# Local attention as a written-out pipeline of seven stages, with a new order of work on every engine

**Profile.** The page is one execution under the profiler, slowest core; times in us unless marked ns, Lnnn a source line. Parts: engine busy times, 40 slices in busy tenths (PEclk is TensorE's granted clock), DMA queues, the critical chain, the costliest instruction groups (busy, mean ns, idle before and its releaser), DMA issues. The chain is left out here.

```text
span 2403.8 us, 43534 instructions
## 1 busy us (share of the span) xinstructions
PE 2169.8 (90%) x16033; PEld 1786.3 (74%) x16033; DVE 1778.7 (74%) x3023; ACT 1659.3 (69%) x4087; POOL 1016.5 (42%) x702
## 2 busy tenths in 40 slices
PE   5799999999999999999999758988887988888877
PEld 2599999999999999999999716766663566666634
DVE  3777777777787777777777568778775587777855
ACT  2477777777777777777777527888883378888832
POOL 3344444444444444444444334344441044444410
PEclk9799999999999999999999879899997998999978
DMA  5000001000011000110001121011110011011100
GB/s 171 19 17 14 15 19 27 17 15 14 14 25 25 13 19 15 25 22 16 14 14 26 21 92 28 22 26 25 23 26 5 1 27 26 22 26 23 25 5 35
DMA packets 97270, 60.81 MB, mean 25 GB/s; under 512 B 71426, under 2 KB 80044, under 8 KB 96564
## 3 DMA queue, kind: packets, MB, share of 16 engines
q1 hardware_dynamic: 97140, 59.08, 10.3%
HBM read 34.16 MB, written 6.55 MB: 17 GB/s over the span
## 5 line engine op out<-in xcount | busy, mean ns | idle before, releaser
L788 DVE TENSOR_TENSOR plA<-turned,phA 128x512 fp32r<-128x512 f32 (+3 forms) x512 | 285.1, 583 | 244.1 <-ACT phA L698 242.8
L684 ACT ACTIVATE p32A<-scA,nm 128x896 f32<-128x896 f32 (+3 forms) x257 | 245.7, 956 | 223.4 <-DVE nm L775 222.6
L846 POOL TENSOR_TENSOR qh<-qf,zero 128x512 fp32r<-128x512 f32 x130 | 135.3, 1041 | 610.5 <-DVE qf L748 610.5
L1337 POOL TENSOR_TENSOR pb_l<-pb_l,rs_l 128x512 f32<-128x512 f32 x128 | 157.5, 1230 | 377.0 <-DVE rs_l L1285 377.0
L698 ACT ACTIVATE phA<-turned 128x512 fp32r<-128x512 f32 (+3 forms) x512 | 251.3, 517 | 70.5 <-PE turned L538 70.5
L775 DVE TENSOR_REDUCE nm<-scA 128x1 f32<-128x896 f32 (+3 forms) x257 | 261.1, 1016 | 9.2 <-PE scA L526 9.2
L538 PE MATMUL turned<-ident,p32A 128*128 128x128 f32 x1664 | 243.9, 275 | 0.0
L1167 ACT ACTIVATE pb_l<-s_ps_l,nm_l,r_l 128x128 f32<-128x128 f32 x512 | 226.9, 459 | 0.0
L550 PE MATMUL po<-phA,vhl 128*128 128x256 f32 (+1 forms) x902 | 220.8, 283 | 0.0
L551 PE MATMUL po<-plA,vhl 128*128 128x256 f32 (+1 forms) x902 | 213.6, 282 | 0.0
L538 PEld LDWEIGHTS turned<-ident,p32A 128*128 128x128 f32 x1664 | 181.4, 141 | 16.9 <-issue 16.9
(11 more groups left out here) (216 smaller groups left out, 6370.7 us busy)
## 6 DMA issues: line engine op xcount, KB each, us to landing
vs_l<-v_l SPq DMA_DIRECT2D x140, 128.0 KB, 2.3
rb<-denominators SPq DMA_DIRECT2D x64, 256.0 KB, 4.1
split_weights<-whl SPq DMA_DIRECT2D x2, 2048.0 KB, 7.0
wts<-split_weights SPq DMA_DIRECT2D x10, 384.0 KB, 4.1
X<-in_xT_dram SPq DMA_DIRECT2D x1, 2048.0 KB
tab_of<-in_rot_dram SPq DMA_DIRECT2D x2, 1024.0 KB
out_dram<-X SPq DMA_DIRECT2D x4, 512.0 KB
w<-in_qkv_dram SPq DMA_DIRECT2D x1, 1536.0 KB, 7.3
```

The costliest lines, as they stand in the source:

```text
L684: act.activation(p32[s][u % 2][:, 0:w], sc[s][:, 0:w], ACT.Exp, bias=nm[:, s, u % 2:u % 2 + 1], accum_out=den[:, e, t:t + 1]).then_inc(exp ...
L788: dve.tensor_tensor(half_block(pl, t, j0, j1), src, half_block(ph, t, j0, j1).bitcast(F32), ALU.subtract).then_inc(pl_ready, 1)
```

**Old kernel.**

| | before |
|---|---|
| median of 3 runs | 2406.57 us (2406.15 to 2411.63) |
| the profiled execution's own time | 2405.91 us |
| its span | 2403.8 us |
| TensorE matmul busy | 2169.8 us (90%) |
| VectorE busy | 1778.7 us (74%) |
| ScalarE busy | 1659.3 us (69%) |
| GpSimd busy | 1016.5 us (42%) |
| mean granted TensorE clock | 0.954 |

**Reference program.**

```python
def local_attention(q, k, v):                 # windows of 64; each sees itself and the one before
    bq = q.reshape(b, h, w, WINDOW, d) * QK_SCALE
    bk, bv = (look_around(bk), look_around(bv))
    sim = jnp.einsum('bhwid,bhwjd->bhwij', bq, bk)
    mask = (i < j) | (i > j + WINDOW) | (j == -1)
    attn = jax.nn.softmax(jnp.where(mask, -big, sim), axis=-1)
    return jnp.einsum('bhwij,bhwjd->bhwid', attn, bv)

def _layer(x, wqkv, qs, ksc, wo, lg, lb, w1, b1, w2, b2):
    q, k, v = split(shift_token(x) @ wqkv)    # to heads
    q = l2norm(q) * qs
    k = l2norm(k) * ksc
    q, k = rotary_xpos(q, k)
    o = local_attention(q, k, v)
    x = x + o @ wo
    ...                                       # layer norm and gated MLP
```

**Change tried.** The loops over 8 turns of four tiles are replaced by a Python loop that writes out 39 rounds, i = -5 to 33; in a round, every engine does its steps for tiles i-1 to i+5, and a step whose tile does not exist is left out. Offsets and tables are constants in place of register values. The work that wrapped around is no longer done. Every step has its own waits, also those that the old order implied. The order in a round is new on each engine. The exponentials of the even heads are now those of tile i+1 and those of the odd heads those of tile i. SyncE moves v once it is copied and the outputs that read the old values are done, in place of waiting for the copy of the outputs.

```diff
-    NIT = NT // X
     NP = LH // 2
     HALO = WIN
+    ROUNDS = range(-5, NT + 2)
...
-        def zoff(it, x):
-            k = x // X
-            turn = (it + (NIT + k)) & (NIT - 1) if k else it
-            return (turn >> 1) * ZW + (turn & 1) * (X * P) + P * (x % X)
...
+        def zoff(t):
+            return (t // TILES) * ZW + P * (t % TILES)
...
-            sp.wait_ge(ready, 2)
-            for x in range(3):
-                sp.wait_ge(v_copied, x + 1)
-                shift_v(x)
-            with sp.Fori(0, NIT) as it:
-                for x in range(X):
-                    sp.wait_ge(oT_ready, it * X + x + 2)
-                    shift_v(x + 3)
-            for x in range(X):
-                sp.wait_ge(v_shifted[x], 32 * (NIT + (1 if x < 3 else 0)))
+            sp.wait_ge(ready, 1)
+            for t in range(NT):
+                x = t % X
+                sp.wait_ge(v_copied, t + 1)
+                if t >= 3:
+                    sp.wait_ge(o_ready, t - 2)
+                sp.dma_start(vs[64:P, x, :], v[0:64, x, :]).then_inc(v_shifted[x], 16)
+                if t < NT - 1:
+                    sp.dma_start(vs[0:64, (x + 1) % X, :], v[64:P, x, :]).then_inc(v_shifted[x], 16)
...
+            def project_qk(t):
+                if not real(t):
+                    return
+                pe.wait_ge(zt_ready, t + 1)
+                if t >= 1:
+                    pe.wait_ge(qk_copied, t)
                 for n in range(2):
-                    w = slice(CH * n, CH * n + CH)
-                    pe.matmul(qk_ps[:, n, :], zh, wh[:, w], start=True, stop=False)
-                    pe.matmul(qk_ps[:, n, :], zh, wl[:, w], start=False, stop=False)
-                    mm = pe.matmul(qk_ps[:, n, :], zl, wh[:, w], start=False, stop=True)
+                    mm = three(qk_ps[:, n, :], zt[:, t % 2, 0, :], zt[:, t % 2, 1, :], slice(CH * n, CH * n + CH))
                 mm.then_inc(qk_ready, 1)
...
+            def scores(e, t):
+                if not real(t):
+                    return
+                x = t % X
+                pe.wait_ge(qT_ready, t + 1)
+                pe.wait_ge(kT_ready, t + 1)
+                if x == 0 and t:
+                    pe.wait_ge(halo, t // X)
+                if t >= 1:
+                    pe.wait_ge(exp_done[e], t)
+                pe.matmul(s_ps[:, e, :], m.identb[:, :], m.lmask[:, 0 if t % TILES == 0 else 1, :], start=True, stop=True)
...
+            def turn_probs(e, t):
+                if not real(t):
+                    return
+                pe.wait_ge(pn_ready[e], t + 1)
+                if t < NT - 1:
+                    pe.wait_ge((qT_ready, kT_ready)[e], t + 2)
+                else:
+                    pe.wait_ge(pt_copied[e], t)
...
+            def turn(n, t):
+                if not real(t):
+                    return
+                pe.wait_ge((turned, rot_ready)[n], t + 1)
+                if t >= 2:
+                    pe.wait_ge(pt_copied[n], t - 1)
+                elif t == 1:
+                    pe.wait_ge((qT_ready, kT_ready)[n], 1)
...
+            def outputs(t):
+                if not real(t):
+                    return
+                x = t % X
+                for e in range(2):
+                    pe.wait_ge(pt_copied[e], t + 1)
+                pe.wait_ge(v_shifted[x], 32 * (t // X) + (32 if t < NT - 1 else 16))
+                if t >= 1:
+                    pe.wait_ge(z_done, t)
...
-            with pe.Fori(0, NIT) as it:
-                for x in range(X):
-                    t = it * X + x
-                    nxt = (x + 1) % X
-                    mask = m.lmask[:, bass.ds((it + 1) & 1, 1), :].rearrange("p a w -> p (a w)") if nxt == 0 else m.lmask[:, 1, :]
-                    pe.wait_ge(zt_ready, t + 4)
-                    pe.wait_ge(qk_copied, t + 3)
-                    project_qk((x + 1) % 2)
-                    pe.wait_ge(v_copied, t + 3)
-                    project_v((x + 1) % 2)
-                    pe.wait_ge(qT_ready, t + 2)
-                    pe.wait_ge(kT_ready, t + 2)
-                    if nxt == 0:
-                        pe.wait_ge(halo, it + 1)
-                    pe.wait_ge(exp_done[0], t + 1)
-                    scores(0, nxt, mask)
-                    pe.wait_ge(pn_ready[0], t + 1)
-                    turn_probs(0)
-                    pe.wait_ge(oT_ready, t + 1)
-                    product()
-                    pe.wait_ge(exp_done[1], t + 1)
-                    scores(1, nxt, mask)
-                    pe.wait_ge(pn_ready[1], t + 1)
-                    turn_probs(1)
-                    pe.wait_ge(rot_ready, t + 3)
-                    pe.wait_ge(pt_copied[0], t + 1)
-                    turn(0, x % 2)
-                    pe.wait_ge(pt_copied[1], t + 1)
-                    turn(1, x % 2)
-                    pe.wait_ge(v_shifted[x], 32 * it + 32)
-                    pe.wait_ge(z_done, t + 1)
-                    outputs(x)
-            pe.wait_ge(oT_ready, NT + 1)
-            product()
+            pe.wait_ge(ready, 1)
+            for i in ROUNDS:
+                project_qk(i + 3)
+                project_v(i + 3)
+                turn(0, i + 1)
+                turn(1, i + 1)
+                outputs(i - 1)
+                scores(0, i + 1)
+                turn_probs(0, i)
+                product(i - 1)
+                scores(1, i + 1)
+                turn_probs(1, i)
...
-            with act.Fori(0, NIT) as it:
-                for x in range(X):
-                    t = it * X + x
-                    exps(0, t, x)
-                    norms(x + 2, t + 3)
-                    take_oT(t + 1)
-                    exps(1, t, x)
-                    copy_qk(t + 4, (x + 1) % 2)
-                    square(t + 4, (x + 1) % 2)
-                    take_v(t + 4, x + 3)
-                    take_pT(0, t)
-                    take_pT(1, t)
-                    take_qT(t + 3)
-                    take_kT(t + 3, x + 2)
-            take_oT(NT + 1)
+            for i in ROUNDS:
+                take_pT(1, i - 1)
+                exps(1, i)
+                take_qT(i + 1)
+                take_kT(i + 1)
+                norms(i + 2)
+                copy_qk(i + 3)
+                take_oT(i - 1)
+                square(i + 3)
+                take_v(i + 3)
+                exps(0, i + 1)
+                take_pT(0, i)
...
-            with dve.Fori(0, NIT) as it:
-                for x in range(X):
-                    t = it * X + x
-                    rotate(t + 3, x % 2)
-                    reciprocal(0, t)
-                    normalise_k(x + 2, t + 3)
-                    maxima(0, t + 1, (x + 1) % X)
-                    reciprocal(1, t)
-                    add_to_z(zoff(it, x - 1), t)
-                    split_tile(zoff(it, x + 4), x % 2, t + 5)
-                    maxima(1, t + 1, (x + 1) % X)
-                    if x == 2:
-                        dve.tensor_copy(kT[:, :, 0:HALO], kT[:, :, X * P:X * P + HALO]).then_inc(halo, 1)
-                    squares(t + 4)
-                    turn_cos(tile_in_batch(it, x + 3), t + 4, (x + 1) % 2)
-            add_to_z((B - 1) * ZW + (TILES - 1) * P, NT)
+            for i in ROUNDS:
+                squares(i + 2)
+                turn_cos(i + 2)
+                reciprocal(1, i)
+                split_tile(i + 5)
+                maxima(0, i + 1)
+                carry_halo(i + 1)
+                rotate(i + 2)
+                add_to_z(i - 1)
+                maxima(1, i + 1)
+                reciprocal(0, i + 1)
+                normalise_k(i + 2)
...
-            with pool.Fori(0, NIT) as it:
-                for x in range(X):
-                    t = it * X + x
-                    normalise(0, t)
-                    normalise(1, t)
-                    pool.wait_ge(qk_copied, t + 4)
-                    pool.wait_ge(turned, t + 3)
-                    turn_sin(tile_in_batch(it, x + 3), (x + 1) % 2)
+                pool.tensor_tensor(o[:, :, :, lo], q[:, :, :, hi], table(1, t % TILES, lo), ALU.mult)
+                pool.tensor_tensor(o[:, :, :, hi], q[:, :, :, lo], table(1, t % TILES, hi), ALU.mult).then_inc(sin_done, 1)
+            for i in ROUNDS:
+                turn_sin(i + 2)
+                normalise(0, i)
+                normalise(1, i)
...
```

More of the change, by code:

```diff
@@ L1019, in table, with real @@
             w = d.stop - d.start
[L1020 to L1024, removed]
+            return tab[:, T, a, :, d].unsqueeze(2).broadcast_to([P, 2, LH, w])
+        def real(t):
+            return 0 <= t < NT
         @block.sync
         def _(sp):
-            def shift_v(x):
-                sp.dma_start(vs[64:P, x % X, :], v[0:64, x % X, :]).then_inc(v_shifted[x % X], 16)
-                sp.dma_start(vs[0:64, (x + 1) % X, :], v[64:P, x % X, :]).then_inc(v_shifted[x % X], 16)
@@ L1044, in _, with three @@
         @block.tensor
         def _(pe):
-            def project_qk(ring):
-                zh, zl = zt[:, ring, 0, :], zt[:, ring, 1, :]
```

(253 more changed lines are left out.)

51 lines of the change are left out of this document (1 added, 50 removed).

**Predicted.** The prediction took a handoff cycle as the bound at 10.7 us a tile, falling to 9.8 us near TensorE's work: 0.9 us x 64 = 58 us, less some 5 us, so 2406.6 - 53 gives 2353 us, range 2322 to 2395.

**Outcome.** Faster: a run takes 5.3% less time than it did.

The changed kernel takes 2278.69 us (median of 4 runs, 2276.72 to 2280.22), the kernel before 2406.36 us beside it: ratio 0.9468, with a 95% interval of 0.9448 to 0.9488, so 127.7 us less. The forecast was 2353 us, with a range from 2322 to 2395.

A forecast was written before the change was run, and what follows sets the result against it.

The forecast's parts named there:

- What ends the idle time is a cycle of handoffs inside one tile.: Local attention: TensorE, ScalarE and VectorE wait 1.1, 1.4 and 1.7 us a tile on one another's and GpSimd's results.
- puts the outputs and the transposes of the next tile between the score parts: Local attention's new order: this placement, with the first half's exponentials a round ahead, gives each handoff most of a round.
- The period comes to TensorE's 9.4 us plus 0.4, so 9.8 us.: Local-attention tile period falls from 10.7 us to TensorE's work plus remaining non-overlap, saving 0.9 us x 64 = 58 us.
- ran under other work: Three projections and one score tile per layer that wrapped around were hidden, so dropping them was given no saving.
- Some 5 us for a longer fill and drain.: Local attention: a loss of some 5 us taken off the 58 us saving, with a light round added at the end.
- The rival: Local attention: program fetching and VectorE late for the scores' maxima form an 11 us tile cycle, 2426 us; chance slower 0.09.
- The casts on VectorE that take 743 ns "stay".: VectorE casts beside GpSimd's work, 743 ns on average, were expected to remain under the new order.

**Why the prediction was wrong.**

The direction was right, and so was the cycle of handoffs as the thing that the order opens. The sum was not: 53 us were forecast and 127.7 measured, because the new period was put too high, because the wrapped tiles were put at nothing, and because the loops had no term. The main cause of the gain is the new order of work, above all that the even heads' exponentials run a round ahead. With the old order put back into the changed kernel it takes 2360.1 us, against 2278.7: the order is worth 81.4 us. With only the lead of the even heads' exponentials taken back it takes 2342.6 us, so without that lead the rest of the new order keeps 17.5 of the 81.4 us, and 63.9 are gone. What the lead would bring by itself in the old order was not measured. The other parts are the written-out code, 29.3 us (the old kernel without its hardware loops takes 2376.1 us against 2405.4), and the absence of the wrapped tiles, together with the new waits, 16.0 us.

Point by point:

- **"What ends the idle time is a cycle of handoffs inside one tile."** Right as to what is waited for. Three waits, 1.1 us of TensorE for GpSimd's probabilities, 1.4 us of ScalarE for the second transposed half, and 1.7 us of VectorE for the product, are gone from the trace after. In the old order an extra 0.5 us copy a tile on ScalarE costs 2.3 us over 64 tiles, which is within the spread of the runs, and vanishes in such a wait, so that engine's amount of work did not set the period. But the length of the cycle can't be summed up from its parts: with the even heads' reciprocal put ahead of the rotation's 1.2 us addition in the kernel before, it took 2388.2 us, 17.2 us less, where the 1.1 us a tile that this was to gain would be 70 us.
- **The new order "puts the outputs and the transposes of the next tile between the score parts".** They stood between the odd heads' scores of one round and the even heads' of the next before, too. What changed on TensorE is that the projections now run ahead of them and not behind them.
- **The period comes to TensorE's 9.4 us plus 0.4, so 9.8 us.** This step failed. The steady period is 9.06 us, so the term was short by 0.74 us x 64 = 47 us. The 9.4 us of busy time were taken for a floor, and they were not: they held the stretches at the lower clock. With a granted clock of 1.00, TensorE is busy 190.85 of 200 us in the changed kernel, 8.65 us a tile. Nor is busy time at one clock a fixed sum: for the same matmuls, all at a clock of 1.00, it is 8.9 us a tile with the old order written out and 8.4 us in the new order without the lead of the even heads. The Trainium skill warns of this on the page Perfetto Trace Analysis, section Identifying the Most-Contended Engine: matmul busy time is not a good measure of how close TensorE is to its limit, and the share of peak arithmetic and the weight-load busy time are to be used instead. The trace before agrees: weight loads were busy for 171.5 of 250 us there, 7.4 us a tile, and the period fell below 9.4.
- **The wrapped tiles "ran under other work"**, so nothing was put down for them. This step failed: they took turns of the pipeline. Before, 31 periods follow the third rotation of a layer, after, 29; the draining part grows from 11.2 to 19.5 us. At 10.82 us a period that is 2 x 10.82 - 8.3 = 13.3 us a layer, 26.7 us in all by the trace, and 16.0 us in the run that left the wrapped tiles out of the old order, where the period was 10.3 us, the drain was longer still (26.9 and 23.5 us) and the new waits were in as well.
- **"Some 5 us for a longer fill and drain."** Right in sign and too small. The filling takes the same 26 us; the drain is longer by 8.3 us a layer, 16.6 us in all. That is the loss already taken off in the 26.7 us above. With the period, 64 x (10.7 - 9.06) = 105 us, this gives 132 us by a rough sum, against 127.7 measured.
- **No term for the loop itself.** This was the third thing missed, 29.3 us. It does not come on top of the sum above: it is the first part of the way from 10.7 to 9.06 us. Written out in the same order, four tiles take 41.0 us and not 42, and between 1500 and 1700 us the granted clock is 1.00 in place of 0.94. In the kernel with loops, tiles of 12.6 to 13.1 us stand beside tiles of 10.2 to 10.8; in one such place the clock had fallen to 0.52 for 7 us after TensorE had been idle for 2.3 of 12 us. From 1500 to 1700 us TensorE's waits for GpSimd's probabilities reach 2.1 us with the loops and 1.2 us without. The falls of the clock there each followed a wait of 1.42 us or more, but not every such wait brought one. How the loops lengthen the waits, and what decides on a fall, the runs don't show.
- **The rival, that bringing in the written-out program and VectorE's lateness make 11 us a tile.** It did not happen. The instruction queues brought 2.66 MB in place of 1.73, and the steady tiles of each written-out kernel differ among themselves by 0.2 to 0.4 us, in a pattern that repeats every four tiles.
- **The casts on VectorE that take 743 ns "stay".** They did not: in the changed kernel they take 196 ns (1500 to 1700 us), while the subtraction behind them went from 747 to 1120 ns. No term of the sum hung on it.

What sets the 9.06 us now is not ScalarE alone: with 0.48 us more work a tile on it the kernel still runs at 9.14. VectorE is busy 196.0 of 200 us in the changed kernel and waits for nobody; its normalisation of k is the last handoff that TensorE waits for. These two lines of it, from 1500 to 1700 us of the trace after (mean ns), show how it gets full. The first is the normalisation of k, the second the subtraction that makes the low half of a split tile:

```profile
L1283 DVE TENSOR_TENSOR t_l<-t_l,r_l 128x512 f32<-128x512 f32 x22 | 39.0, 1770 | 0.0
...
L1245 DVE TENSOR_TENSOR zt_l<-Z,zt_l 128x128 fp32r<-128x128 f32 x23 | 25.8, 1120 | 0.8
```

Where no GpSimd instruction is running as they start, the same two take 0.65 and 0.29 us, so some 1.9 us of each 9.06 us period go to running beside GpSimd. The Trainium skill has a rule for this, on the page SBUF — State Buffer, section Who interferes with whom: a VectorE instruction with both inputs in SBUF contends with a GpSimd instruction that reads SBUF, and the later one blocks. This trace agrees: both instructions read two SBUF operands, and a normalisation of k that starts at 1503.67 us, while a GpSimd instruction runs until 1504.9, ends at 1505.44, 0.5 us after it; the instructions with a PSUM operand (the additions to Z, 283 ns) are not stretched. That VectorE sets the new period is read from its busy time and the waits alone; no run was made to take work from it. In the run with the extra copy on ScalarE it happened to be busy 190.8 us in place of 196.0, and the period did not fall, as ScalarE was then full (199.3 of 200 us). So less work on VectorE alone could bring the period down to about ScalarE's own 8.66 us, the time of its list estimated from that run, and not further.

**What to carry to other kernels.**

When several engines idle by turns, write down for one tile how long each result has between its making and its use, and move the producers that feed a chain of three or four engines a whole round ahead: here taking that one move back out of the new order cost 64 us of its 81. Don't take TensorE's busy time at a lowered clock, or one that includes overlapped and waiting instructions, as the floor of a new period. Tiles that a loop computes once too often cost whole turns, even if their results are unused.

**What the runs showed of the hardware.**

- A ScalarE with a busy share of 98.8% still took 0.48 us more work a tile (5% of the period) while the period rose by 0.08 us, 5 us over 64 tiles; the kernel's time rose by 3.3 us, within the spread of the runs. The Perfetto Trace Analysis page of the Trainium skill (Identifying the Most-Contended Engine) calls the busy share a fair measure for ScalarE; here it was fair only to within some 4%, an estimate from 8.66 us of work in a period of 9.06. The time from start to start, 0.48 us for an instruction that shows 0.60 us, gave the true sum.
- The same GpSimd product, the normalisation of the probabilities, takes from 1.04 to 1.99 us, and VectorE's normalisation of k from 0.65 to 1.78 us, by what runs beside it. Putting a reciprocal ahead of an addition, which was to gain 1.1 us of start time, kept 0.27 us a tile (17.2 / 64).
- Loops with register operands cost 29.3 us over 16 turns in two layers, about half of it not in the turns but in stretches of TensorE at the lower clock, an estimate from the long tiles (12.6 to 13.1 against 10.2 to 10.8 us, three a layer, and one or two of 11.5).
